# Weight sums and row work at other steps, and the second product in three places of a pair

**Profile.** One profiled execution on the slowest core, in us unless ns is written; L12 is line 12 of the kernel. 1 busy time (PEld: TensorE's weight loads), 2 busy tenths in 40 slices (PEclk: granted clock), 3 DMA queues, 4 the chain that ended last, 5 costly groups with the idle time before them and its releaser, 6 DMA issues.

```text
span 938.2 us, 13391 instructions
## 1 busy us (share of the span) xinstructions
PE 903.9 (96%) x4617; PEld 521.9 (56%) x4617; DVE 687.2 (73%) x1201; ACT 406.9 (43%) x1044; POOL 414.6 (44%) x432
## 2 busy tenths in 40 slices
PE   8999999999999999999999999999987899998998
PEld 6788534444445888734444444444454556665664
DVE  4998888887766898888888877578476657665445
ACT  1384475555553276277555556444222222221211
POOL 0581115464531770113556763265665654552113
PEclk9999999999999999999999999999999999999999
DMA  9835423456876516312344668502221221203001
GB/s 325 319 127 187 104 65 90 80 88 133 184 173 175 203 64 208 88 19 46 72 96 96 132 140 205 175 1 63 62 91 39 69 40 45 40 15 72 1 1 45
DMA packets 159048, 97.98 MB, mean 104 GB/s; under 512 B 129922, under 2 KB 130562, under 8 KB 157956
## 3 DMA queue, kind: packets, MB, share of 16 engines
q1 hardware_dynamic: 158404, 96.50, 39.6%
q10 hardware_dynamic: 576, 0.62, 0.2%
HBM read 61.18 MB, written 4.19 MB: 70 GB/s over the span
## 4 chain that ended last, share of the span: by engine, by line
PE 68%; issue 9%; DVE 8%; POOL 7%; DMA 3%; ACT 3%; SPq 1%; DVEq 0%; POOLq 0%
PE pair L1404 14%; PE acc L1426 14%; PE pair L1508 12%; PE kvp L1338 9%; PE pair L1360 5%; PE kvp L1448 4%; PE kvp L1440 4%; PE acc L1448 3%; POOL x L564 2%; DVE mx L855 1%; DVE qk_bias L870 1%; ACT ls L743 1%; PE acc L1350 1%; POOL qk_bias L635 1%; DMA ls<-ctxT_dram 1%
## 5 line engine op out<-in xcount | busy, mean ns | idle before, releaser
L1508 PE MATMUL pair<-mreg,qk_bias 128*128 128x512 f16 x768 | 190.9, 384 | 2.0 <-DVE qk_bias L1244 2.0
L1404 PE MATMUL pair<-mreg,hT 128*128 128x512 f16 x768 | 171.6, 379 | 2.7 <-DMA hT<-xs 2.7
L1404 PEld LDWEIGHTS pair<-mreg,hT 128*128 128x128 f16 x768 | 74.6, 98 | 96.6 <-issue 4.4
L743 ACT ACTIVATE ls<-ls,ntop 128x64 f32<-128x64 f32 x512 | 125.7, 339 | 0.0
L717 ACT ACTIVATE qk_bias<-qk_bias,vec,dn_f 128x512 f32<-128x512 f32 x48 | 39.1, 815 | 187.4 <-DVE qk_bias L1022 187.4
L1426 PE MATMUL acc<-vreg,pt_hi 128*128 128x512 f16 x512 | 115.7, 379 | 0.8 <-DMA pt_hi<-ph 0.8
L1508 PEld LDWEIGHTS pair<-mreg,qk_bias 128*128 128x128 f16 x768 | 75.6, 99 | 70.3 <-DVE qk_bias L1244 3.3
L635 POOL TENSOR_SCALAR qk_bias<-qk_bias,up 128x512 f16<-128x512 f32 x64 | 46.7, 730 | 139.8 <-ACT qk_bias L717 139.2
L574 POOL TENSOR_TENSOR ls<-ls,tot 128x1024 f32<-128x1024 f32 x32 | 61.2, 1914 | 74.6 <-DVE tot L1065 74.6
L1244 DVE SCALAR_TENSOR_TENSOR qk_bias<-qk_bias,up 128x512 f16<-128x512 f32 x64 | 64.0, 1000 | 39.8 <-POOL qk_bias L635 38.7
L1426 PEld LDWEIGHTS acc<-vreg,pt_hi 128*128 128x128 f16 x512 | 50.0, 98 | 61.4 <-DMA pt_hi<-ph 1.5
(11 more groups left out here) (173 smaller groups left out, 1517.6 us busy)
## 6 DMA issues: line engine op xcount, KB each, us to landing
vreg<-weights_dram SPq DMA_DIRECT2D x48, 512.0 KB, 5.7
ls<-w_dram SPq DMA_DIRECT2D x48, 256.0 KB, 2.9
mreg<-weights_dram SPq DMA_DIRECT2D x15, 512.0 KB, 5.6
x<-x_dram SPq DMA_DIRECT2D x4, 1024.0 KB, 5.8
vreg<-w_dram SPq DMA_DIRECT2D x4, 1024.0 KB, 5.5
mreg<-w_dram SPq DMA_DIRECT2D x4, 1024.0 KB, 7.5
y_dram<-x SPq DMA_DIRECT2D x16, 256.0 KB, 2.1
qk_bias<-rows_dram SPq DMA_DIRECT2D x2, 256.0 KB, 6.4
```

The source lines that it names most:

```text
L743: last = a.activation(ls[:, slot, at], ls[:, slot, at], ACT.Exp, bias=ntop[:, slot, h:h + 1])
L1404: last = t_.matmul(pairs[slot][:, grp * BLK:(grp + 1) * BLK], hT[:, slot, half * C + c, :], m16[:, grp * GH:(grp + 1) * GH, b, c, mhalf, : ...
L1508: last = t_.matmul(pairs[q // 2][:, (q % 2) * BLK:(q % 2 + 1) * BLK], gh[:, n % 2, half, q * P:(q + 1) * P], w[:, whalf], start=(r == 0 an ...
```

**Old kernel.**

- median of 3 runs: 938.07 us (936.57 to 940.96)
- profiled execution, its own time: 940.05 us
- its span: 938.2 us
- TensorE matmul busy: 903.9 us, 96%
- VectorE, ScalarE, GpSimd busy: 687.2 us (73%), 406.9 us (43%), 414.6 us (44%)
- MLP of batch 0 in the trace: from about 594 to 670.6 us
- first pair of batch 1, last matmul: 670.6 us, about 935 us

**Computes.**

```python
def _forward(x, ...):          # x: (4, 512, 512)
    ...                        # two cross-attention layers
    h = _layer_norm(x, ln_mlp_scale, ln_mlp_offset)
    h = jax.nn.gelu(h @ w_fc1 + b_fc1, approximate=False) @ w_fc2 + b_fc2   # w_fc1: (512, 2048), w_fc2: (2048, 512)
    return x + h
```

**Patch.** The weight sums are made in another rhythm: five sets in batch 0 (a set every third step, from step 2) and three in batch 1; both halves of a set stand in one step. Row work for batches 2 and 3 is done one step earlier on GpSimd and stands, on VectorE, behind the sixth sum and ahead of `g_lo(n)`; `terms_hi` moves to the end of pairs 2 and 5. The queue of loads is put in a matching order. In each pair the second product stands in three places: half a block ahead of the third product, half behind it, and a whole block ahead of the seventh (before: in five places).

```diff
+SUM_STEPS = (2, 5, 8, 11, 14, 17, 20, 23)
+SUMS_AHEAD = 5
+SUM_PAIRS = (1, 3, 4)
...
+        def row_step(b, f):
+            return f + 1 if b else f
...
             load_raw(0)
+            load_raw(1)
+            load_raw(2)
             turn_terms(1, 0)
-            load_raw(1)
+            load_raw(3)
+            load_raw(4)
             turn_terms(1, 1)
-            load_raw(2)
-            load_raw(3)
+            load_raw(5)
             store_rows(0)
-            load_raw(4)
-            load_raw(5)
-            turn_terms(2, 0)
             load_raw(6)
             load_raw(7)
+            turn_terms(2, 0)
             turn_terms(2, 1)
...
+                e = row_step(b, f)
                 if b + 1 < B:
-                    if f in (1, 2):
-                        rstd_mlp(k + f - 1)
...
+                    if e in (1, 2):
+                        rstd_mlp(k + e - 1)
...
-                if n in (5, 11):
-                    weight_sums(0, n == 5)
-                if n in (14, 15):
-                    weight_sums(1, n == 14)
-                if b == 1 and f % 2 == 0 and f // 2 + 2 < NF:
-                    weight_sums(f // 2 + 2, True)
-                    weight_sums(f // 2 + 2, False)
+                if n in SUM_STEPS:
+                    weight_sums(SUM_STEPS.index(n))
...
# ScalarE
-                if n == 12:
-                    sums_hi(0)
+                if n % 3 == 0 and n:
+                    sums_hi(n // 3 - 1)
...
-                    if b + 1 < B and i in (3, 6):
-                        terms_hi(2 * b + i // 6)
-                    if b == 1 and i + 1 < NF:
-                        sums_hi(i + 1)
+                    if b == 1 and i in SUM_PAIRS:
+                        sums_hi(SUMS_AHEAD + SUM_PAIRS.index(i))
                     act.wait_ge(s_comb, SUMS * k + 7)
                     gelu(g32[:, 1], g32[:, 1], NF + i).then_inc(s_gelu, 1)
+                    if b + 1 < B and i in (2, 5):
+                        terms_hi(2 * b + i // 5)
...
# VectorE
-                if f == 12:
-                    sums_lo(0)
+                if f % 3 == 0 and f:
+                    sums_lo(f // 3 - 1)
...
                     if i or b > 1:
                         g_lo(n - 1)
-                    if b + 1 < B:
-                        rows_step(b, 2 * i)
...
                     add(u2, acc[1][:, 0:HB], u2, SUMS * k + 6)
+                    if b + 1 < B:
+                        rows_step(b, 2 * i)
                     g_lo(n)
...
-                    if b == 1 and i + 1 < NF:
-                        sums_lo(i + 1)
+                    if b == 1 and i in SUM_PAIRS:
+                        sums_lo(SUMS_AHEAD + SUM_PAIRS.index(i))
...
# TensorE, fc1_pair
                 product(b, kvp[1], s2, E_T2)
-                if k:
-                    fc2(n - 2, (0, 1))
-                else:
-                    fc2(n - 1, (0, 1))
+                fc2(n - 2 if k else n - 1, (0, 1))
+                if k == 0:
                     pe.wait_ge(s_xr, ATT)
                 product(b, acc[0], s1, E_T1)
+                fc2(n - 2 if k else n - 1, (2, 3))
                 pe.wait_ge(s_p1, k + 1)
                 product(b, kvp[0], a12, E_B21)
-                fc2(n - 2 if k else n - 1, (2,))
                 pe.wait_ge(s_comb, SUMS * k + 1)
                 product(b, kvp[1], s4, E_B22)
-                fc2(n - 2 if k else n - 1, (3,))
                 if k:
                     pe.wait_ge(s_comb, SUMS * k)
                 product(b, acc[1], s3, E_T3)
                 if k:
-                    fc2(n - 1, (0, 1))
+                    fc2(n - 1)
                 pe.wait_ge(s_comb, SUMS * k + 6)
                 product(b, acc[1], a22, E_T4)
-                if k:
-                    fc2(n - 1, (2, 3))
```

More of the change, by code:

```diff
@@ L544, in terms_lo, with weight_sums @@
                                     ALU.subtract).then_inc(s_elo, 1)
-            def weight_sums(i, first):
+            def weight_sums(i):
                 a11, a12 = w_raw[:, 0, 0:HB], w_raw[:, 0, HB:2 * HB]
                 a21, a22 = w_raw[:, 1, 0:HB], w_raw[:, 1, HB:2 * HB]
[L549 to L554, removed]
-                else:
[L556 to L559, removed]
+                pool.wait_ge(s_raw, 32 * (i + 1))
+                if i:
+                    pool.wait_ge(s_slo, i)
+                g.tensor_tensor(w_sum[:, 0], a21, a22, ALU.add).then_inc(s_wchain, 1)
+                g.tensor_tensor(w_sum[:, 2], a11, a21, ALU.subtract)
+                pool.wait_ge(s_wchain, 2 * i + 1)
+                g.tensor_tensor(w_sum[:, 1], w_sum[:, 0], a11, ALU.subtract).then_inc(s_wchain, 1)
+                pool.wait_ge(s_wchain, 2 * i + 2)
+                g.tensor_tensor(w_sum[:, 3], a12, w_sum[:, 1], ALU.subtract).then_inc(s_wsum, 1)
             def add_crow(n):
@@ L636, in _ @@
                                 ALU.mult, ALU.mult).then_inc(s_ghi, 1)
+                e = row_step(b, f)
                 if b + 1 < B:
-                    if f in (1, 2):
-                        rstd_mlp(k + f - 1)
[L640 to L649, removed]
-                if n in (5, 11):
-                    weight_sums(0, n == 5)
-                if n in (14, 15):
-                    weight_sums(1, n == 14)
-                if b == 1 and f % 2 == 0 and f // 2 + 2 < NF:
-                    weight_sums(f // 2 + 2, True)
-                    weight_sums(f // 2 + 2, False)
+                    if e in (1, 2):
+                        rstd_mlp(k + e - 1)
+                    if e in (7, 8):
+                        rstd_mlp(k + e - 5)
+                    if e in (3, 4):
+                        affine_mlp(k + e - 3)
+                    if e in (9, 10):
+                        affine_mlp(k + e - 7)
+                    if e in (6, 12):
+                        terms_lo(2 * b + e // 12, True)
+                    if e in (7, 13):
+                        terms_lo(2 * b + e // 13, False)
+                if n in SUM_STEPS:
+                    weight_sums(SUM_STEPS.index(n))
                 if f >= 12:
@@ L991, in rows_step @@
                 k = TPB * (b + 1)
+                e = row_step(b, f)
                 for r, at in enumerate((1, 2, 7, 8)):
-                    if f == at + 1:
+                    if e == at + 1:
                         norm_mlp(k + r)
                 for r, at in enumerate((1, 2, 7, 8)):
-                    if f == at:
+                    if e == at:
                         stats_mlp(k + r)
-                p = 2 * b + f // 11
+                p = 2 * b + e // 11
+                if e in (5, 11):
+                    terms(p, True)
                 if f in (5, 11):
-                    terms(p, True)
-                if f - (1 if b else 0) in (5, 11):
                     terms(p, False)
```

**After the run.** Faster: a run takes 1.3% less time than it did.

The changed kernel takes 926.5 us (median of 4 runs, 926.39 to 927.04) against 938.04 us before: ratio 0.9874, 95% interval 0.985 to 0.9898. It is 11.5 us faster. The profiled execution took 926.42 us, with a span of 924.6 us.

What follows compares the result with a forecast made beforehand. TensorE, busy almost without a break in the MLP, was taken to set the end by its waits. From 938.1 us, less a ceiling of 23, plus 4.8 (batch 0), 1.3 (tail) and 2 (leftover waits): 923 us, range 917 to 931.

Steps and rivals of the forecast that it cites:

- Waits for weight sums go: MLP batch 1: most of the other 11 us of TensorE idle, the second product waiting for sums made one pair ahead, is removed.
- A whole second-product block (of `fc2`) in place of half a block covers the seventh product's waits, 5.0 us: Batch 1: six waits for the VectorE sum reading the sixth product, 5.0 us, are covered by a 2.6 us block.
- The 2.6 us wait for the turned rows of batch 3 goes: TensorE's 2.6 us wait for batch 3's turned rows disappears, since its terms are finished some 4 us earlier.
- The clock gives back 3 and 1.5 us: Batch 1's granted clock of 0.96 is worth some 3 us; a dip after the 2.6 us wait about 1.5.
- Ceiling 23 us, less 2 for leftover waits and 1.3 for the tail: Most to be gained: 15.8 + 2.6 + 3 + 1.5, about 23 us; batch 1 leftovers add 2, the tail 1.3.
- The sums cost 4.8 us in batch 0, at steps 2 and 8: Four GpSimd operations behind a late row statistic delay the high half; a block waits about 2.4 us, twice: 4.8.
- The tail's wait grows by 1.3 us: At the tail the last seventh product runs half a block later, same chain behind it; the 0.63 us wait grows 1.3.
- The rival named: Batch 0 sets stall TensorE about 3 us each, clock dips, batch 1 low halves stay delayed: near 943 us; slower given 0.04.

**Why the prediction was right on the time and wrong in two of its steps.**

In batches 1 to 3 the first matrix product is made in pairs of blocks, by seven smaller products each; the last of them, the seventh, waits for a VectorE sum. An activation block is split into a high 16-bit half (GpSimd) and a low one (VectorE), and the MLP's second matrix product, `fc2`, reads both. "Row work" is the normalising and summing of the next batch's rows.

The prediction was 923 us (917 to 931) and the kernel takes 926.5 us, 1.3% less than the 938.0 before. The main cause of the gain is that weight sums and row work no longer stand in TensorE's way in batch 1: that batch went from 97.0 to 79.8 us and batches 2 and 3 gave 4.2 more, 21.4 us together. Making five sets of weight sums in batch 0 took 10.4 us of it back there (76.8 to 87.2). Moving the weight sums alone left 935.0 us, so they paid for little more than themselves (12.7 gained in batch 1, 11.4 lost in batch 0); the row work, moved on top of them with `fc2` in its old places, brought 926.6 us, and is worth 8.4 us: the waits of the seventh product fell from 5.2 to 1.0 us and those for turned rows from 3.8 to nothing. The three places of `fc2` are worth nothing in the end: with them put back alone the kernel took 926.6 us, and made alone in the kernel before they cost 0.33% (940.1 against 937.1 us). Beside moved sums and the old row work they gave 933.7 against 935.0 us, which the two intervals do not separate. The row work was not tried without the sums, and its two parts, one step earlier on GpSimd and behind the sixth sum on VectorE, not apart.

Point by point:

- "Waits for weight sums go." Right. They were 10.5 us and are gone, in the change and with the sums moved alone.
- "A whole second-product block (of `fc2`) in place of half a block covers the seventh product's waits, 5.0 us." The waits did fall to 1.0 us, and for another reason. This step failed, and that its 5.0 us came out nearly right is luck. With nothing but the places of `fc2` changed, those waits fell by 2.8 us, and the waits for weight sums and for low halves grew by 5.4. With the weight sums moved alone the waits were still 5.2 us; with the row work moved too, and the old places kept, they were 1.0. The longest of them in the kernel before, 2.5 us in pair 5 of batch 1, came from VectorE: it stood in the row work, waiting 2.1 us for GpSimd, ahead of the sums that the seventh product needed. With the row work behind the sixth sum it does not stand ahead of them. The lines below are VectorE and TensorE of the kernel before at that place.

```profile
724.22 0.55 DVE L987 TENSOR_SCALAR vreg<-x,mv_m,rstd_m 128x512 f32<-128x512 f32 x1 [2.12 <-POOL vreg L543]
...
727.34 1.46 PE L1448 MATMUL acc<-mreg,vreg 128*128 128x256 f16 x6 [2.47 <-DVE xh L1022]
```

- "The 2.6 us wait for the turned rows of batch 3 goes, the terms being finished some 4 us earlier." Right. They were finished 4.6 us ahead of need and are now 9.2 us ahead. With the row work alone put back, waits of 2.5 us at batch 3 and 1.5 at batch 2 returned.
- "The clock gives back 3 and 1.5 us." Right in kind: the granted clock of batches 1 and 3 rose from 0.96 and 0.98 to 1.00, and TensorE's busy time there fell by 4.4 and 1.5 us, of which the clock's own share was not measured. Not foreseen was a slow stretch in batch 0, which cost 1.5 us right behind the longest new wait.
- "Ceiling 23 us, less 2 for leftover waits and 1.3 for the tail", 19.7 outside batch 0. Slightly low: 21.4 us were gained there, with 2.9 us of leftover waits in batch 1 and 0.4 more at the tail already taken off.
- "The sums cost 4.8 us in batch 0, at steps 2 and 8, as they stand behind a row statistic that comes late." This term of the sum was mis-sized: 10.4 us. The forecast let the low half at block 9 end 1.3 us ahead of the `fc2` block that reads it; in the kernel before it takes 1.67 us there, beside a GpSimd row operation, and ends at 640.58 us, 0.5 us ahead of the block at 641.10 (lines below). The waits foreseen at 2.4 us each were 2.25 and 3.58; three more of 0.75, 0.71 and 1.76 us came at other blocks, and the slow clock. The reason given covers only part: with the sums put ahead of the row work of their step the kernel took 922.4 us, 4.1 less, of which 2.5 in batch 0: 1.1 of waits, and the slow block, which did not come. With the sum operations of batch 0 cut to one column it took 919.7 us, with 7.0 of the 10.4 us gone. So about two thirds come with the full-size GpSimd operations: their own time, what they add to VectorE's operations beside them, and the slow block, 1.5 us. The other 3.4 us, four waits of 0.75 to 1.07, remained with the low halves on VectorE, the high halves on ScalarE and the hand-overs. How these 3.4 divide was not measured.

```profile
638.77 1.26 POOL L529 TENSOR_TENSOR vreg<-vreg 128x512 f32<-128x512 f32 x1
...
638.91 1.67 DVE L1244 SCALAR_TENSOR_TENSOR qk_bias<-qk_bias,up 128x512 f16<-128x512 f32 x1 [1.81 <-POOL qk_bias L635]
```

- "The tail's wait grows by 1.3 us." It grew by 0.43, from 0.63 to 1.06; with only the places of `fc2` put back it was 0.62, so the mechanism is there at a third of the size.

Outside batch 0 the gain was foreseen 1.7 us too small, in batch 0 the cost 5.6 us too small; that is the 3.9 us by which the MLP of the profiled execution gained less (11.0) than the sum had (14.9). The rival named, about 943 us with TensorE stalled in batch 0, a slow clock behind the stalls and the low halves of batch 1 held up by the row work, had the first two right; of the third only 1.5 us showed (waits of 0.32, 0.50 and 0.65 us in batch 1), and it was wrong in that it took batch 1 to gain nothing.

VectorE and GpSimd slow each other in every one of these traces. A sum operation takes 0.72 us beside an idle VectorE, and mostly 1.17 us beside a conversion to a low half; VectorE's conversion takes 0.75 us alone, about 1.2 beside a sum operation and 1.67 to 1.75 beside the 512-column row operations. The Trainium skill, GPSIMD Engine Reference, section "Specifications", states that GpSimd shares its SBUF interfaces with VectorE, with contention for VectorE instructions that read two inputs from SBUF; the low-half conversion is such an instruction, and the trace agrees.

TensorE's granted clock fell behind some of the waits: 0.63 over 4.09 us behind 3.58 us of idle time, and 0.53 over 3.59 us in the kernel before behind 2.27 us. The Trainium skill, TensorE: Matmul & The Clock Gate, section "What's actually happening", names 1.2 and 2.4 GHz as the only two levels; stretches between 0.5 and 1 are then mixtures of the two, which fits blocks of 12 matmuls that took 4.26 instead of 2.76 us.

**What to carry to other kernels.**

A wait is named after the operation that came last; ask what stood ahead of it in that engine's queue before more work is put in front of the waiter. Here the longest of the seventh product's waits was VectorE held by GpSimd in row work earlier in its queue: reordering TensorE alone only passed the time on to the next wait, and moving the row work, once the weight sums were moved, removed it.

Work moved off a late stage isn't free in an earlier one that looks idle: GpSimd was busy 46 of 77 us in batch 0, and five sets at 3 to 4.5 us fitted by the sum and still cost 10.4 us, about two thirds of it with the GpSimd operations, as a high half that has to come on time stood behind them in an in-order queue. Compare a moved block with the slack of the one operation behind it, here 0.5 us, and not with the engine's idle share.

**What the runs showed of the hardware that was not expected.**

The clock did not fall after every wait of the same length. The 3.58 us wait at block 9 of batch 0 was followed by a slow block (4.26 us) in the changed kernel, and the equal wait of 3.59 us in the kernel with the row work put back was not (2.76 us), while in that same run a wait of 2.27 us was (4.45 us, granted clock 0.60). With the weight sums moved alone both were, and the block behind 3.59 us took 5.30 us at a granted clock of 0.50, the lower of the two levels throughout. Each costs 1.3 to 2.5 us, and two runs of the same code can differ by that.

GpSimd operations of one column took 0.19 us each beside an idle VectorE, but 0.62 to 1.25 us each while VectorE ran low-half conversions and row additions (649.93 to 653.2 us of the run with one-column sums; the profile's spans on GpSimd are rough), so the slowing is not in proportion to what the operation moves.
